# A layer of two feed-forward parts on eight cores: a new load order, a shorter warm-up, more PSUM reads on ScalarE and new engine orders

**Profiler page.** One profiled execution on the slowest core, in us unless ns is written; L12 is line 12 of the kernel. 1 busy time (PEld: TensorE's weight loads), 2 busy tenths in 40 slices (PEclk: granted clock), 3 DMA queues, 4 the chain that ended last, 5 costly groups with the idle time before them and its releaser, 6 DMA issues.

```text
span 91.9 us, 1326 instructions; the slowest of 8 cores (88.2 to 91.9 us)
## 1 busy us (share of the span) xinstructions
PE 86.5 (94%) x487; PEld 54.5 (59%) x487; DVE 67.8 (74%) x138; ACT 55.9 (61%) x74; POOL 1.4 (2%) x7
## 2 busy tenths in 40 slices
PE   4999399999999999999999999999999999999980
PEld 1346288884488888888899343454434744455560
DVE  5476686999981487299979896499997697985350
ACT  6011946919905978978770999699874778106000
POOL 0000000000000000100010000100000000000000
PEclk9999999888888888888888888899999999999999
DMA  1979999999999999999999999983000000000032
GB/s 41 253 175 326 317 332 317 309 327 324 318 334 333 345 311 331 335 339 296 312 353 321 310 328 352 263 292 134 3 0 0 0 0 0 0 0 7 0 142 87
DMA packets 6934, 19.68 MB, mean 214 GB/s; under 512 B 592, under 2 KB 976, under 8 KB 6928
## 3 DMA queue, kind: packets, MB, share of 16 engines
q1 hardware_dynamic: 6928, 19.60, 66.7%
HBM read 19.08 MB, written 0.52 MB: 213 GB/s over the span
## 4 chain that ended last, share of the span: by engine, by line
PE 85%; DMA 9%; SPq 2%; DVE 1%; issue 0%
PE bank L876 34%; PE bank L924 15%; PE bank L906 14%; PE bank L941 11%; DMA w_s_raw<-in_w_s 9%; PE bank L962 5%; PE bank L857 4%; PE bank L951 1%; SPq L426 1%; PE bank L848 1%; DVE x_normed L815 1%; SPq L392 0%; SPq L427 0%
## 5 line engine op out<-in xcount | busy, mean ns | idle before, releaser
L876 PE MATMUL bank<-xT_split,w_up_split 128*128 128x256 f16 (+1 forms) x240 | 31.4, 303 | 0.0
L876 PEld LDWEIGHTS bank<-xT_split,w_up_split 128*128 128x128 f16 (+1 forms) x240 | 26.4, 111 | 5.4 <-issue 0.4
L487 ACT ACTIVATE w_up_split<-w_raw 128x1024 f16<-128x1024 f32 (+1 forms) x10 | 10.2, 1031 | 9.1 <-DMA w_raw<-in_w_f 5.0
L663 DVE SCALAR_TENSOR_TENSOR w_up_split<-w_raw,w_up_split 128x1024 f16<-128x1024 f32 (+1 forms) x10 | 11.8, 1193 | 4.5 <-ACT w_up_split L487 4.5
L924 PE MATMUL bank<-w_down_raw,term 128*128 128x512 f32 x28 | 14.7, 671 | 0.0
L906 PE MATMUL bank<-w_down_raw,h_split 128*128 128x512 f16 (+1 forms) x60 | 13.4, 379 | 0.0
L941 PE MATMUL bank<-w_bit,xqT 128*128 128x512 bf16 (+1 forms) x48 | 10.5, 376 | 0.0
L516 ACT ACTIVATE dump<-w_bit 128x2752 int8<-128x2752 f32 x4 | 10.0, 2489 | 0.5 <-issue 0.5
L906 PEld LDWEIGHTS bank<-w_down_raw,h_split 128*128 128x128 f16 (+1 forms) x60 | 5.8, 97 | 7.0 <-issue 0.6
L924 PEld LDWEIGHTS bank<-w_down_raw,term 128*128 128x128 f32 x28 | 5.8, 213 | 6.0 <-issue 5.8
L941 PEld LDWEIGHTS bank<-w_bit,xqT 128*128 128x128 bf16 x48 | 4.9, 102 | 6.3 <-issue 3.8
(11 more groups left out here) (84 smaller groups left out, 81.7 us busy)
## 6 DMA issues: line engine op xcount, KB each, us to landing
w_raw<-in_w_f SPq DMA_DIRECT2D x9, 512.0 KB, 13.1
w_bit<-in_w_bg SPq DMA_DIRECT2D x4, 688.0 KB, 20.2
w_bit<-in_w_bu SPq DMA_DIRECT2D x4, 688.0 KB, 22.8
w_down_raw<-in_w_down SPq DMA_DIRECT2D x3, 768.0 KB, 16.9
w_down_raw<-in_w_poly SPq DMA_DIRECT2D x3, 512.0 KB, 14.8
w_raw<-in_w_bd SPq DMA_DIRECT2D x1, 1280.0 KB, 26.3
w_raw<-in_w_bd SPq DMA_DIRECT2D x1, 768.0 KB, 26.3
xin<-in_x SPq DMA_DIRECT2D x2, 256.0 KB, 3.0
```

The costliest lines, as they stand in the source:

```text
L487: nc.scalar.mul(SPLIT[:, r % RING, 0, 0:cols], RAW_words[:, 512 * (1 + 2 * j):512 * (1 + 2 * j) + cols], WS).then_inc(w_hi, 1)
L663: nc.vector.scalar_tensor_tensor(SPLIT[:, r % RING, 1, 0:cols], RAW_words[:, 512 * (1 + 2 * j):512 * (1 + 2 * j) + cols], WS, SPLIT[:, r % ...
L876: ins = nc.tensor.matmul(to, SPLIT[:, r % RING, wp, o:o + n], xT[:, xp, k, :], start=(k == 0 and wp == xp), stop=(k == KC - 1 and wp == 1))
```

**Old kernel.**

| | before |
|---|---|
| time, median of 3 runs (lowest to highest) | 99.07 us (94.27 to 99.43) |
| time of the profiled execution | 93.66 us |
| its span on the slowest core | 91.9 us |
| spans of the other cores | 88.2 to 91.8 us |
| TensorE matmuls busy | 86.5 us (94%) |
| VectorE / ScalarE busy | 67.8 us (74%) / 55.9 us (61%) |
| share of TensorE in the chain that ended last | 85% |
| `w_s` load in that chain | 9% |
| granted TensorE clock, 0 to 10.85 / 10.85 to 25 / 25 to 50.3 us | 1.00 / 0.89 / 0.81 |
| the same, 50.3 to 72.7 / 72.7 us to the end | 0.91 / 1.00 |
| read from HBM by the core | 19.08 MB |

**Computes.**

```python
xn = layernorm(x)                                   # 512 wide, no gain, no bias
# float part: S = 128, F = 1248, G = 6
up    = xn @ up_w.T
delta = xn @ gate_w.T - local_point
out   = up @ local_approx_output.T
for m in 1..6:                                      # exp(m*log|delta| - discount) with its sign
    d = delta**m * exp(-discount[m-1])              # m = 5, 6: only where |delta| <= 2.5
    out += (d * up) @ fuse_weight[:, :, m-1].T
out  += (silu(xn @ ffn_gate_w.T) * (xn @ ffn_up_w.T)) @ ffn_down_w.T
# bit part: I = 1376; weights become -1, 0, 1 by their own mean absolute value
xq   = int4_quant(xn)
g, u = bitlinear(xq, w_gate), bitlinear(xq, w_up)
p    = int8_quant(relu(g)**2 * u)                   # scale from the row's largest value
out2 = bitlinear(p, w_down)
return x + out + out2
```

**Patch.** The `s` weights are loaded ahead of the first `f` tile, and later loads change places. The warm-up has 19 matmuls on zeros where it had 24. ScalarE takes over `x_hi` and `first_term`, which read PSUM or its copy, and one rounding of the down weights. The products are rounded, clipped, transposed and copied in two parts of 6 and 5 chunks where there was one step for each row tile, and the second row tile's transposes go behind `bit_down` of the first. `down` 1 goes behind the last `f_tile`. The flags `S_HALVES`, `DMA_XQ` and `DMA_Q8` are off, so code under them isn't run.

```diff
-ROUND_ACT = []
+ROUND_ACT = [(DOWN, 1)]
 
 LOW_POOL = []
 
 LOADS = [
-    ("f", 0), ("s",), ("f", 1), ("d", 0), ("f", 2), ("f", 3), ("d", 1), ("f", 4), ("f", 5), ("f", 6),
-    ("bit", GATE, 0), ("f", 7), ("bit", GATE, 1), ("f", 8), ("bit", GATE, 2), ("bit", GATE, 3), ("f", 9),
-    ("bit", UP, 0), ("bit", UP, 1), ("bit", UP, 2), ("bit", UP, 3), ("bd", 0), ("bd", 1), ("d", 2), ("bd", 2),
-    ("bd", 3), ("d", 3), ("d", 4), ("d", 5), ("d", 6), ("d", 7),
+    ("s",), ("f", 0), ("f", 1), ("f", 2), ("d", 0), ("bit", GATE, 0), ("f", 3), ("f", 4), ("f", 5), ("f", 6),
+    ("f", 7), ("f", 8), ("bit", GATE, 1), ("bit", GATE, 2), ("bit", GATE, 3), ("f", 9), ("bit", UP, 0),
+    ("bit", UP, 1), ("bit", UP, 2), ("bit", UP, 3), ("d", 1), ("bd", 0), ("bd", 1), ("d", 2), ("bd", 2), ("bd", 3),
+    ("d", 3), ("d", 4), ("d", 5), ("d", 6), ("d", 7),
 ]
 PE_ORDER = [
-    ("s_product",), ("f_tile", 0), ("f_tile", 1), ("xq_transposes", 0), ("xq_transposes", 1), ("down", 0),
-    ("down", 1), ("f_tile", 2), ("f_tile", 3), ("f_tile", 4), ("f_tile", 5), ("f_tile", 6), ("f_tile", 7),
-    ("f_tile", 8), ("f_tile", 9), ("down", 2), ("down", 3), ("down", 4), ("bit_pair", 0), ("bit_pair", 1),
-    ("bit_pair", 2), ("down", 5), ("bit_pair", 3), ("down", 6), ("down", 7), ("down", 8), ("bit_pair", 4),
-    ("bit_pair", 5), ("q8_transposes", 0), ("down", 9), ("down", 10), ("down", 11), ("down", 12), ("down", 13),
-    ("down", 14), ("down", 15), ("q8_transposes", 1), ("down", 16), ("bit_down", 0), ("bit_down", 1),
+    ("s_product",), ("f_tile", 0), ("xq_transposes", 0), ("xq_transposes", 1), ("down", 0), ("f_tile", 1),
+    ("f_tile", 2), ("f_tile", 3), ("f_tile", 4), ("f_tile", 5), ("f_tile", 6), ("f_tile", 7), ("f_tile", 8),
+    ("f_tile", 9), ("down", 1), ("down", 2), ("down", 3), ("down", 4), ("bit_pair", 0), ("bit_pair", 1),
+    ("bit_pair", 2), ("bit_pair", 3), ("down", 5), ("bit_pair", 4), ("bit_pair", 5), ("down", 6), ("down", 7),
+    ("q8_transposes", 0, 0), ("q8_transposes", 0, 1), ("down", 8), ("down", 9), ("down", 10), ("down", 11),
+    ("down", 12), ("down", 13), ("down", 14), ("down", 15), ("down", 16), ("bit_down", 0), ("q8_transposes", 1, 0),
+    ("q8_transposes", 1, 1), ("bit_down", 1),
 ]
 ACT_ORDER = [
-    ("root",), ("w_hi", 0), ("x32", 0), ("x32", 1), ("x_abs", 0), ("w_hi", 1), ("w_hi", 2), ("x_abs", 1), ("ratios",),
-    ("w_hi", 3), ("xqT_copy", 0), ("silu_table",), ("silu", 0), ("w_hi", 4), ("w_hi", 5), ("w_hi", 6),
-    ("bit_sum", GATE, 0), ("silu", 1), ("h_hi", 0), ("w_hi", 7), ("w_hi", 8), ("bit_sum", GATE, 1), ("silu", 2),
-    ("h_hi", 1), ("w_hi", 9), ("bit_sum", UP, 0), ("silu", 3), ("h_hi", 2), ("bit_sum", UP, 1), ("silu", 4),
-    ("xqT_copy", 1), ("h_hi", 3), ("bit_sum", DOWN, 0), ("h_hi", 4), ("bit_sum", DOWN, 1), ("bit_sum", DOWN, 2),
-    ("gate_sq", 0), ("d_hi", 0), ("gate_sq", 1), ("gate_sq", 2), ("d_hi", 1), ("d_hi", 2), ("gate_sq", 3),
-    ("q8_rounded", 0), ("d_hi", 3), ("gate_sq", 4), ("gate_sq", 5), ("q8T_copy", 0), ("d_hi", 4), ("q8_rounded", 1),
-    ("q8T_copy", 1),
+    ("root",), ("x32", 0), ("x_hi", 0), ("w_hi", 0), ("x32", 1), ("x_hi", 1), ("x_abs", 0), ("x_abs", 1),
+    ("first_term",), ("w_hi", 1), ("ratios",), ("w_hi", 2), ("silu_table",), ("w_hi", 3), ("xqT_copy", 0),
+    ("w_hi", 4), ("silu", 0), ("w_hi", 5), ("xqT_copy", 1), ("w_hi", 6), ("h_hi", 0), ("silu", 1), ("w_hi", 7),
+    ("bit_sum", GATE, 0), ("w_hi", 8), ("h_hi", 1), ("silu", 2), ("bit_sum", GATE, 1), ("w_hi", 9), ("silu", 3),
+    ("h_hi", 2), ("bit_sum", UP, 0), ("bit_sum", UP, 1), ("silu", 4), ("h_hi", 3), ("h_hi", 4), ("bit_sum", DOWN, 0),
+    ("bit_sum", DOWN, 1), ("bit_sum", DOWN, 2), ("gate_sq", 0), ("gate_sq", 1), ("gate_sq", 2), ("d_hi", 0),
+    ("d_hi", 1), ("gate_sq", 3), ("q8_rounded", 0, 0), ("q8_rounded", 0, 1), ("bit_rounded", DOWN, 1), ("d_hi", 2),
+    ("gate_sq", 4), ("d_hi", 3), ("d_hi", 4), ("gate_sq", 5), ("q8T_copy", 0, 0), ("q8_rounded", 1, 0),
+    ("q8_rounded", 1, 1), ("q8T_copy", 0, 1), ("q8T_copy", 1, 0), ("q8T_copy", 1, 1),
 ]
 DVE_ORDER = [
-    ("stats", 0), ("stats", 1), ("rstd",), ("normed", 0), ("normed", 1), ("expos",), ("w_lo", 0), ("x_hi", 0),
-    ("x_lo", 0), ("x_hi", 1), ("x_lo", 1), ("ident_bf16",), ("first_term",), ("w_lo", 1), ("quant", 0), ("quant", 1),
-    ("term", 1), ("w_lo", 2), ("term", 2), ("term", 3), ("term", 4), ("w_lo", 3), ("term", 5), ("f_product", 0),
-    ("w_lo", 4), ("w_lo", 5), ("w_lo", 6), ("f_product", 1), ("h_lo", 0), ("term", 6), ("w_lo", 7), ("w_lo", 8),
-    ("bit_means", GATE), ("f_product", 2), ("w_lo", 9), ("bit_rounded", GATE, 0), ("bit_rounded", GATE, 1),
-    ("h_lo", 1), ("bit_clipped", GATE, 0), ("h_lo", 2), ("f_product", 3), ("bit_clipped", GATE, 1), ("bit_means", UP),
-    ("bit_rounded", UP, 0), ("f_product", 4), ("bit_clipped", UP, 0), ("bit_rounded", UP, 1), ("bit_clipped", UP, 1),
-    ("h_lo", 3), ("h_lo", 4), ("b_scale", 0), ("bit_means", DOWN), ("bit_rounded", DOWN, 0), ("b_product", 0),
-    ("b_max", 0), ("d_lo", 0), ("b_product", 1), ("b_product", 2), ("b_max", 1), ("b_max", 2), ("q_scale", 0),
-    ("d_lo", 1), ("b_product", 3), ("q8_clipped", 0), ("d_lo", 2), ("b_max", 3), ("d_lo", 3), ("b_product", 4),
-    ("b_scale", 1), ("b_max", 4), ("b_product", 5), ("b_max", 5), ("q_scale", 1), ("d_lo", 4),
-    ("bit_rounded", DOWN, 1), ("q8_clipped", 1), ("bit_clipped", DOWN, 0), ("bit_clipped", DOWN, 1),
-    ("bit_rounded", DOWN, 2), ("bit_clipped", DOWN, 2), ("add_float", 0), ("add_float", 1), ("out_scale", 0),
-    ("add_bit", 0), ("out_scale", 1), ("add_bit", 1), ("add_bit", 2),
+    ("stats", 0), ("stats", 1), ("rstd",), ("normed", 0), ("normed", 1), ("ident_bf16",), ("x_lo", 0), ("expos",),
+    ("w_lo", 0), ("x_lo", 1), ("quant", 0), ("quant", 1), ("w_lo", 1), ("w_lo", 2), ("w_lo", 3), ("term", 1),
+    ("w_lo", 4), ("f_product", 0), ("term", 2), ("w_lo", 5), ("term", 3), ("f_product", 1), ("w_lo", 6), ("h_lo", 0),
+    ("w_lo", 7), ("w_lo", 8), ("h_lo", 1), ("term", 4), ("f_product", 2), ("term", 5), ("w_lo", 9),
+    ("bit_means", GATE), ("h_lo", 2), ("bit_rounded", GATE, 0), ("bit_clipped", GATE, 0), ("bit_rounded", GATE, 1),
+    ("f_product", 3), ("f_product", 4), ("bit_means", UP), ("bit_clipped", GATE, 1), ("bit_rounded", UP, 0),
+    ("bit_rounded", UP, 1), ("bit_clipped", UP, 0), ("bit_clipped", UP, 1), ("b_scale", 0), ("term", 6), ("h_lo", 3),
+    ("h_lo", 4), ("bit_means", DOWN), ("b_product", 0), ("b_max", 0), ("bit_rounded", DOWN, 0), ("b_product", 1),
+    ("b_product", 2), ("b_max", 1), ("b_max", 2), ("q_scale", 0), ("d_lo", 0), ("q8_clipped", 0, 0), ("b_scale", 1),
+    ("b_product", 3), ("q8_clipped", 0, 1), ("d_lo", 1), ("d_lo", 2), ("bit_clipped", DOWN, 0), ("d_lo", 3),
+    ("b_product", 4), ("b_max", 3), ("b_max", 4), ("d_lo", 4), ("b_product", 5), ("bit_clipped", DOWN, 1),
+    ("b_max", 5), ("q_scale", 1), ("bit_rounded", DOWN, 2), ("bit_clipped", DOWN, 2), ("out_scale", 0),
+    ("q8_clipped", 1, 0), ("q8_clipped", 1, 1), ("add_float", 0), ("add_bit", 0), ("out_scale", 1), ("add_float", 1),
+    ("add_bit", 1), ("add_bit", 2),
 ]
...
             return GU[:, o:o + GW // 2].bitcast(BF16)[:, I * (k % 2):I * (k % 2 + 1)]
 
+
+        Q_PARTS = [(0, 6), (6, NI)]
+        NQ = len(Q_PARTS)
+
+        def q_cols(part):
+            return slice(I_CHUNKS[Q_PARTS[part][0]][0], sum(I_CHUNKS[Q_PARTS[part][1] - 1]))
+
         MEANS = 4
         QUANT = 4
         STATS = 3
...
+            def first_term_act():
+                act.wait_ge(s_ready, 1)
+                act.wait_ge(expo_ready, 3)
+                scale = WS if S_HALVES else 1.0
+                nc.scalar.mul(t32[:, 0, :], banks[:, 6, 0:TOK], SCALE_T / scale).then_inc(term_ready, 1)
+                nc.scalar.activation(delta[:, :], banks[:, 7, 0:TOK], ACT.Identity, scale=1.0 / scale,
+                                     bias=nlp[:, 0:1]).then_inc(s_used, 1)
+
             def ratios():
-                act.wait_ge(expo_ready, 2)
+                act.wait_ge(expo_ready, 3)
                 nc.scalar.activation(ratio[:, :], expo[:, :], ACT.Exp).then_inc(ratio_ready, 1)
...
 
-            def q8_rounded(t):
-                act.wait_ge(scale_v, SCALE * (t + 1))
-                nc.scalar.mul(q16[:, t, :], prod[:, t, :], qs[:, t:t + 1]).then_inc(q8_round, 1)
-
-            def q8T_copy(t):
-                lo, hi = q8_banks(t)
-                act.wait_ge(q8_tp, t + 1)
-                nc.scalar.copy(q8T[:, t, 0:8, :], lo.rearrange("p (c t) -> p c t", t=P))
-                nc.scalar.copy(q8T[:, t, 8:NI - 1, :], hi[:, 0:(NI - 9) * P].rearrange("p (c t) -> p c t", t=P))
-                nc.scalar.copy(q8T[0:TAIL, t, NI - 1, :], hi[0:TAIL, (NI - 9) * P:(NI - 8) * P]).then_inc(q8T_ready, 1)
+            def q8_rounded(t, part):
+                if part == 0:
+                    act.wait_ge(scale_v, SCALE * (t + 1))
+                cols = q_cols(part)
+                nc.scalar.mul(q16[:, t, cols], prod[:, t, cols], qs[:, t:t + 1]).then_inc(q8_round, 1)
+
```

(132 more changed lines are left out.)

**Estimate beforehand.** The prediction took TensorE to bound the kernel: about 0.8 us lost at the start and about 0.8 us at the end make +1.6 us on 94.3 us, about 95.9 us, range 93.4 to 99.9 us.

**Outcome.** New time over old: 0.9891, so faster.

| | before | after |
|---|---|---|
| time, median of 15 runs (lowest to highest) | 94.36 us (93.78 to 99.76) | 94.16 us (92.84 to 95.47) |
| ratio, undisturbed runs of each | | 0.9891, 95% interval 0.9848 to 0.9935 |
| time of the profiled execution / span of its slowest core | 93.66 / 91.9 us | 93.22 / 91.4 us |
| spans of all cores, same execution | 88.2 to 91.9 us | 89.0 to 91.4 us |
| mean granted clock of the cores, same execution | 0.909 to 0.936 | 0.981 to 1.000 |

The medians of all runs differ by 0.2 us.

A forecast was written before the change was run, and what follows sets the result against it.

The forecast's parts named there:

- the start: At the `s` product: ScalarE's second copy waits for the `f` weights, a loss of about 0.8 us.
- the end: Ahead of the last `bit_down`: nothing covers the copy after its transposes, so TensorE stands for about 0.8 us.
- the five warm-up matmuls: In the warm-up at the start: having five fewer matmuls was claimed to be worth little.
- The sum, +1.6 us: Whole kernel: the losses at start and end together, +1.6 us on 94.3 us, giving about 95.9 us.
- the step that took TensorE as having no gap from the `s` product on: From the `s` product on: TensorE's matmuls follow each other without a visible gap, and the change removes none.
- the orders in the middle: Middle of the kernel: the new orders give other engines more slack, which TensorE doesn't need; no gain counted.

**Why the prediction was right and wrong.**

The measured outcome, 1.1% faster, comes from the clock that TensorE was granted. In the 15 measured executions of the changed kernel all 120 cores had a mean grant of 0.96 or more, and in its profile TensorE is busy for 80.3 us. The profile of the kernel before has 0.81 on all eight cores for most of 16 to 60 us, a mean of 0.909 to 0.936, and 86.5 us busy. Both kernels were run again on two chips; a core that was granted 0.81 for a long stretch is called limited here (its mean is under 0.94). On the first chip, where every core of both was limited, the change made the kernel slower: 96.57 us against 94.39 us beside it. On the second chip, where only the changed kernel had the full clock on all cores, it made it faster by 5.9 us: 93.97 us against 99.86 us. What gives the changed kernel the full clock on one chip and not on the other stays open, and so does which part of the change does it: on the second chip only the shorter warm-up was tried alone, and with it the kernel before took 99.88 us. The clocks of the timed runs of the kernel before in the main comparison were not kept. That they were limited is inferred: its profiled execution was, on all eight cores, and each of its 16 other recorded executions on the first chip and 7 on the second had limited cores. Its times there (93.71 to 94.90 us but for one of 100.05 us on the first chip, 99.41 to 99.97 us on the second) are also the two groups of the main comparison, 93.78 to 94.99 us and 99.07 to 99.76 us.

**Right: the start.** The prediction said that ScalarE's new order holds the second copy of the transposed rows behind the first `f` weights, and that the `s` product ends 0.8 us later for it. On one limited core of each kernel (core 1, same chip) `f_tile` 0, the next work of TensorE, starts at 14.92 us where it had started at 14.01 us, 0.9 us later; the mean over cores 0 to 3 is 0.7 us. With both copies put ahead of the `f` weights `f_tile` 0 starts at about 13.0 us on these cores, and the kernel took 94.92 us in place of 96.57 us, so the order of the copies costs 1.65 us.

**Right: the end.** A loss of about 0.8 us was foreseen ahead of the last `bit_down`, since its transposes have nothing behind them to cover the copy. The traces have a wait of 0.6 us there on every core. All in all, the stretch from the first `bit_pair` to the last matmul takes 32.6 us in the changed kernel and 31.9 us in the old order, both on cores at the full clock (rows below). Right too: the five warm-up matmuls are worth nothing here; with 24 of them the changed kernel took 96.23 us against 96.57 us.

**The sum, +1.6 us, holds only at an equal, low grant.** Measured there: 96.57 - 94.39 = +2.2 us, and +1.4 us in the mean span of a core (93.1 against 91.7 us). The slowest core sets the time, and on cores 0 to 3 of the first chip, which are the slowest, the low grant comes back near 80 us and lasts longer in the changed kernel (6 to 7 us, against 3 to 4 us). By the granted clocks between the first `bit_pair` and the last matmul, in one trace of each, that is about 0.6 us more lost (2.0 against 1.4 us), an estimate; the prediction had no term for it.

**Wrong: the step that took TensorE as having no gap from the `s` product on, and the orders in the middle as worth nothing.** It was read from a trace in which TensorE had a mean grant of 0.91, and the prediction took that clock over as it was. The table of the profile before had 0.81 from 25 to 50.3 us, and the DMA engines were full in it (a share of 0.99); the question of what happens at 1.00 wasn't asked. At 1.00 TensorE reaches `down` 3 ahead of the poly load that it needs (the third one), which lets it go on at 49.8 to 52.3 us in both orders, and everything after starts from there. The changed kernel waits 4.1 us for poly loads on its slowest core; a core with the old order and the full clock waits 4.4 us in one piece. So the loss at the start is swallowed. What comes after the wait takes nearly equally long. These are `down` 3, the first `bit_pair` and the last `bit_down`, first in the changed kernel on a core at 1.000 with a span of 88.8 us, then in the kernel before with 19 warm-up matmuls, on a core with a span of 88.4 us that had 1.00 from there on until its last matmul:

```profile
50.02 3.70 PE L1006 MATMUL bank<-w_down_raw,term 128*128 128x512 f32 x8 [2.30 <-DMA w_down_raw<-in_w_poly]
53.55 6.54 PE L1023 MATMUL bank<-w_bit,xqT 128*128 128x512 bf16 x32
...
83.61 2.58 PE L1050 MATMUL bank<-w_up_split,q8T 128*128 128x256 bf16 x22 [0.61 <-ACT q8T L592]
...
50.02 3.70 PE L924 MATMUL bank<-w_down_raw,term 128*128 128x512 f32 x8 [1.87 <-DMA w_down_raw<-in_w_poly]
53.91 4.82 PE L941 MATMUL bank<-w_bit,xqT 128*128 128x512 bf16 x24 [0.18 <-DVE w_bit L707]
...
80.83 4.95 PE L962 MATMUL bank<-w_up_split,q8T 128*128 128x512 bf16 x33
```

From the end of the wait to the end of the span it is 38.8 us in the changed kernel and 38.4 us in the old order. Over all unlimited cores of the second chip the mean spans are 90.3 us after and 90.9 us before. At the full clock the rewrite of the orders is thus worth next to nothing either way. The answer of +1.6 us to a case that came out at 1.1% less lacked this rival, the one with another clock.

The Trainium skill bears on this, page "TensorE: Matmul & The Clock Gate", section "Seeing it yourself": a limiter against peak current takes a die to 13/16 of 2.4 GHz once three of its cores run dense matmuls. The level agrees with the 0.81 (13/16 = 0.8125) of the limited cores in all traces. That it takes the whole die isn't what the second chip shows: in one execution cores 0 and 1 had means of 0.963 and 0.962, while cores 2 and 3 of the same die had 0.847. Nor did dense matmuls on all cores bring it every time: in the changed kernel on the second chip TensorE was busy for 28.9 us or more of the 31 us from 14 to 45 us on each of the eight cores, and none was at 0.81.

**What to carry to other kernels.**

Read the granted clock of the busiest stretch before calling a chain free of gaps. A chain without a gap at 0.81 can be one that waits for its loads at 1.00, so work out both, from the same DMA rows. Here the time lost ahead of a point that a load sets cost nothing at the full clock and all of itself at the low one. Compare two kernels only between cores with the same grant, and a kernel with a part of it undone only on the same chip.

**What the runs showed of the hardware.**

- The grant of 0.81 is no constant of a kernel or a chip. One and the same changed kernel had it on all 48 cores recorded on the first chip and on none of 32 on the second, while the kernel before had it on all on the first chip and on 36 of 56 cores on the second.
- It comes and goes by pairs of cores (0 and 1, 2 and 3, and so on), and not with the matmuls alone. In the traces of the first chip it began between 15 and 24 us and ended between 52 and 64 us, most often near 60 us, while TensorE stayed busy and the loads ran out. On cores 4 to 7 it was also broken off for 4 to 5 us within that time, in all but one of these traces. On cores 0 to 3 it came back 18 to 23 us after it had ended, in all but one of them on all four, in that one on two. In the trace of the second chip with limited cores it held from 14 or 18 us to the end, with spans of 96.7 to 97.9 us on these four cores and of 88.4 to 91.7 us on the four others.
- A wait can be followed by a lower grant. On the slowest core of the profile after, the grant falls to 0.50, the 1.2 GHz level, from about 52 to 55 us, right behind the second wait of 2.28 us (us; busy times; grant, DMA share, GB/s):

```profile
50.00:52.00 2.00, 1.09 (x3) 0.54 (x4) 2.00 (x3) 2.00 (x1) 0.00 (x0) 0.95 1.05 314
52.00:54.00 2.00, 2.00 (x4) 0.96 (x3) 1.93 (x7) 0.79 (x3) 0.00 (x0) 0.50 0.94 308
54.00:56.00 2.00, 2.00 (x4) 0.63 (x3) 0.59 (x1) 1.91 (x3) 0.00 (x0) 0.70 0.95 278
```

  The eight `down` matmuls behind the wait take 5.40 us there and 3.70 us on cores whose grant stayed at 1.00. That is 1.7 us on some cores and none on others, and part of why the changed kernel's times spread from 92.84 to 95.47 us. The length of the wait doesn't settle which: another core of the same execution waited 2.66 us and kept 1.00, and on the second chip the stretch came after 1.95 us on one core and not after 2.31 us on another. Over its 15 executions the cores with a mean grant of 0.99 or more had a mean span of 89.6 us, those near 0.98 one of 90.8 us, and those near 0.96 one of 92.4 us.
